# Causal attention layer: projections and splits of the next batch issued eight to ten units earlier, both score products over all 512 columns

### What is the reference?

```python
def _attention(x, wq, wk, wv, wo):
    B, S, _ = x.shape
    q = (x @ wq).reshape(B, S, HEADS, HEAD_DIM).transpose(0, 2, 1, 3)
    k = (x @ wk).reshape(B, S, HEADS, HEAD_DIM).transpose(0, 2, 1, 3)
    v = (x @ wv).reshape(B, S, HEADS, HEAD_DIM).transpose(0, 2, 1, 3)
    q = q * cos + _rotate_half(q) * sin
    k = k * cos + _rotate_half(k) * sin
    scores = jnp.einsum('bhqd,bhkd->bhqk', q, k) * HEAD_DIM ** (-0.5)
    causal = jnp.triu(jnp.ones((S, S), bool), k=1)
    scores = jnp.where(causal, -jnp.inf, scores)
    attn = jax.nn.softmax(scores, axis=-1)
    out = jnp.einsum('bhqk,bhkd->bhqd', attn, v)
    return out.transpose(0, 2, 1, 3).reshape(B, S, EMBED) @ wo

h = x + _attention(_rmsnorm(x, g1), wq, wk, wv, wo)
y = h + _moe(_rmsnorm(h, g2), w_router, wg, wu, wd)
```

### Which lines change?

For the causal layer the places of the transpose, of the four projections, of the rotary products and sums, and of the two splits move from (1, 1) to (2, 10) up to (0, 13) to (1, 15). The stores of both tensors' parts are issued before the third group's row maxima are loaded, and not on both sides of it. Both score products of the causal layer compute all 512 columns; what VectorE and ScalarE read of them stays as it was.

```diff
-SPLIT_AT = {DECAYED: [(1, 6), (1, 9), (2, 2), (2, 6)], CAUSAL: [(1, 12), (2, 7)]}
+SPLIT_AT = {DECAYED: [(1, 6), (1, 9), (2, 2), (2, 6)], CAUSAL: [(1, 6), (1, 12)]}
...
-TURN_AT = {DECAYED: (0, 15), CAUSAL: (1, 1)}
-QUERIES_AT = {DECAYED: (1, 3), CAUSAL: (1, 4)}
+TURN_AT = {DECAYED: (0, 15), CAUSAL: (0, 13)}
+QUERIES_AT = {DECAYED: (1, 3), CAUSAL: (0, 15)}
+KEYS_AT = {DECAYED: (1, 14), CAUSAL: (1, 4)}
...
-                for i in range(n // 2):
+                for i in range(n if kn == CAUSAL else n // 2):
                     store_parts(p, kn, 1 - par, i)
                 if ka:
                     load_max_rows(scored(b, 2, par, ka, kp))
-                for i in range(n // 2, n):
+                for i in range(n if kn == CAUSAL else n // 2, n):
                     store_parts(p, kn, 1 - par, i)
...
-                keys = SEQ if kind == DECAYED else P * (qt + 1)
+                keys = SEQ
                 nc.tensor.matmul(ps[:, 0:keys], head_rows(par, Q_UP, h, TERM_ROWS)[:, P * qt:P * (qt + 1)],
...
-                    nc.tensor.matmul(ps[:, SEQ:2 * SEQ - P * kt], head_rows(par, K_DOWN, h, ROWS)[:, keys],
-                                     head_rows(par, Q_UP, h, ROWS)[:, P * kt:SEQ], start=True, stop=True)\
+                    nc.tensor.matmul(ps[:, SEQ:2 * SEQ], head_rows(par, K_DOWN, h, ROWS)[:, keys],
+                                     head_rows(par, Q_UP, h, ROWS)[:, :], start=True, stop=True)\
                       .then_inc(b_scored, 1)
...
-                        if (g, u) == (1, 8) and kn == CAUSAL:
+                        if (g, u) == (1, 1) and kn == CAUSAL:
                             take_bank(qrot_taken, p - decayed + 1)
...
-                        if (g, u) == (1, 14) and kn:
+                        if (g, u) == KEYS_AT.get(kn):
                             take_bank(k_taken, p + 1)
...
-                        if (g, u) == (2, 2) and kn == CAUSAL:
+                        if (g, u) == (1, 8) and kn == CAUSAL:
                             take_bank(krot_taken, p - decayed + 1)
...
-                            first = SEQ - P * (kt + 1) if kind == DECAYED else SEQ
+                            first = SEQ - P * (kt + 1) if kind == DECAYED else SEQ + P * kt
                             act.wait_ge(b_scored, 64 * nb + UNITS * ng + u + 1)
```

More of the change, by code:

```diff
@@ L709, in body @@
                     for u in range(UNITS):
-                        if (g, u) == (1, 9) and kn == CAUSAL:
+                        if (g, u) == (1, 2) and kn == CAUSAL:
                             dve.wait_ge(qrot_made, p - decayed + 1)
@@ L808, in body @@
                             dve.sem_inc(q_taken, 1)
-                        if (g, u) == (1, 14) and kn == CAUSAL:
+                        if (g, u) == (1, 4) and kn == CAUSAL:
                             dve.wait_ge(k_made, p + 1)
@@ L921, in body @@
                                                         minus_half[:, :], ALU.pow).then_inc(chain_done, 1)
-                        if (g, u) == (1, 9) and kn == CAUSAL:
+                        if (g, u) == (1, 3) and kn == CAUSAL:
                             wait_apart(pool, pool_passed, qrot_taken, p - decayed + 1)
@@ L925, in body @@
                               .then_inc(scaled_ready, 1)
-                        if (g, u) == (2, 3) and kn == CAUSAL:
+                        if (g, u) == (1, 9) and kn == CAUSAL:
                             wait_apart(pool, pool_passed, krot_taken, p - decayed + 1)
```

### What did one profiled run look like?

One profiled execution on the slowest core, in us unless ns is written; L12 is line 12 of the kernel. 1 busy time (PEld: TensorE's weight loads), 2 busy tenths in 40 slices (PEclk: granted clock), 3 DMA queues, 4 the chain that ended last, 5 costly groups with the idle time before them and its releaser, 6 DMA issues. The chain is left out here.

```text
span 2813.4 us, 60471 instructions
## 1 busy us (share of the span) xinstructions
PE 2047.8 (73%) x15467; PEld 897.6 (32%) x15467; DVE 1814.8 (65%) x6236; ACT 1537.5 (55%) x2969; POOL 1231.5 (44%) x2050
## 2 busy tenths in 40 slices
PE   3888888888888888888878788888871111499960
PEld 1233222223323333322222222232221111488850
DVE  3787778787778787666667666666633333466656
ACT  1687777777777776755556555555551111244423
POOL 1354445454445444433334333333323555355556
PEclk9999999999999999977789778888875555699985
DMA  4344434443344444332233322333205000332224
GB/s 115 96 104 106 110 105 126 102 108 105 104 105 104 105 121 98 79 80 62 65 71 90 79 62 65 70 88 76 63 17 173 31 31 29 95 113 94 72 71 143
DMA packets 246413, 248.53 MB, mean 88 GB/s; under 512 B 21750, under 2 KB 216136, under 8 KB 245896
## 3 DMA queue, kind: packets, MB, share of 16 engines
q1 hardware_dynamic: 236968, 225.80, 31.9%
q0 software_dynamic: 9088, 18.89, 2.0%
HBM read 130.95 MB, written 115.20 MB: 87 GB/s over the span
## 5 line engine op out<-in xcount | busy, mean ns | idle before, releaser
L615 ACT ACTIVATE probs<-score_b 128x640 f32<-128x640 f32 (+4 forms) x2048 | 1113.2, 568 | 663.6 <-PE score_b L470 380.2
L742 DVE CUSTOM_DVE_ANT_0 junk<-score_a,decay 128x512 bf16<-128x512 f32 x1024 | 683.5, 686 | 235.2 <-PE score_a L447 217.9
L447 PE MATMUL score_a<-near 48*128 48x512 bf16 (+3 forms) x1552 | 569.1, 379 | 234.9 <-DVE maxima L742 162.7
L488 PE MATMUL heads_sum<-probs,values 128*9 128x256 f32 (+3 forms) x6144 | 567.3, 475 | 0.1
L447 PEld LDWEIGHTS score_a<-near 48*128 48x128 bf16 x1552 | 146.2, 95 | 801.8 <-DVE maxima L742 563.6
L742 DVE CUSTOM_DVE_ANT_0 junk<-score_a,causal 128x128 bf16<-128x128 f32 (+3 forms) x528 | 252.5, 488 | 211.0 <-PE score_a L447 187.0
L470 PE MATMUL score_b<-near 51*128 51x512 bf16 (+3 forms) x1024 | 315.3, 351 | 83.1 <-ACT probs L615 79.8
L868 POOL TENSOR_SCALAR_AFFINE_SELECT probs<-probs 128x512 f32<-128x512 f32 x256 | 163.2, 637 | 444.5 <-ACT probs L615 444.3
L861 POOL TENSOR_SCALAR_AFFINE_SELECT probs<-probs 128x512 f32<-128x512 f32 x256 | 175.6, 686 | 375.1 <-ACT probs L615 375.0
L464 PE MATMUL score_b<-near 51*128 51x128 bf16 (+3 forms) x1024 | 307.5, 309 | 2.9 <-ACT probs L615 1.4
L466 PE MATMUL score_b<-far 51*128 51x512 bf16 (+3 forms) x1024 | 296.3, 304 | 0.0
(11 more groups left out here) (200 smaller groups left out, 3154.3 us busy)
## 6 DMA issues: line engine op xcount, KB each, us to landing
near<-split_terms SPq DMA_DIRECT2D x128, 384.0 KB, 8.1
split_terms<-parts SPq DMA_DIRECT2D x96, 384.0 KB, 3.1
split_terms<-parts SPq DMA_DIRECT2D x96, 256.0 KB, 3.1
far<-split_terms SPq DMA_DIRECT2D x256, 96.0 KB, 2.5
split_terms<-parts SPq DMA_DIRECT2D x96, 128.0 KB, 3.4
rows<-gathered_rows SPq DMA_DIRECT2D x39, 264.0 KB, 2.7
x_in<-in_x SPq DMA_DIRECT2D x32, 256.0 KB, 3.3
rows<-returned_rows SPq DMA_DIRECT2D x32, 256.0 KB, 3.4
```

The costliest lines, as they stand in the source:

```text
L447: nc.tensor.matmul(ps[:, 0:keys], head_rows(par, Q_UP, h, TERM_ROWS)[:, P * qt:P * (qt + 1)], head_rows(par, K_DOWN, h, TERM_ROWS)[:, 0:ke ...
L488: last = nc.tensor.matmul(heads_sum[32 * j:32 * j + HD + 1, first:end], values[par][:, kt, HEADS_PER_GROUP * g + j, :], probs[:, slot, at: ...
L615: nc.scalar.activation(probs[:, u, 0:wide], score_b[u % 2][:, first:first + wide], ACT.Exp).then_inc(b_exped, 1)
L742: nc.vector.tensor_tensor_reduce(out=junk[:, u % 4, 0:keys], in0=ps[:, 0:keys], in1=table, scale=1.0, scalar=NEG, op0=op, op1=ALU.max, acc ...
```

### How long did it take before?

| | |
|---|---|
| median of 3 runs | 2812.63 us (2800.64 to 2815.53) |
| the profiled execution's own time | 2815.17 us |
| its span | 2813.4 us |
| mean granted TensorE clock | 0.849 |
| TensorE / VectorE / ScalarE / GpSimd busy | 73% / 65% / 55% / 44% |

### Faster or slower?

New time over old: 1.0238, so slower.

The changed kernel takes 2872.67 us (median of 4 runs, 2861.94 to 2878.9) against 2809.57 us before in the same comparison: a ratio of 1.0238, 95% interval 1.0191 to 1.0284. It is slower by about 63 us. In the traces the last exponentials of the causal layer end at 2158.2 us, before at 2096.6 us: the loss lies in that layer.

The account below looks back on a forecast made before the run. No engine was taken as full, but TensorE as setting the pace at low clock; batches of 58.7 us would take 51 to 54, 5 to 6 less, so 16 batches save about 90 us: 2725 us, range 2640 to 2840.

Parts of the forecast that it names:

- The wait for the load of the next batch's terms (the near load) vanishes: At the causal layer's batch boundary: loading some eight units sooner, 6 us or more, covers waits of at most 3.7 us.
- this wait is the reason for the lost clock: In the causal layer: low-clock stretches follow the batch boundary, where TensorE waits; without the wait, the reason for them vanishes.
- The added columns cost about 6 us a batch: Wider score products in the causal layer: at most 10 us a batch of TensorE time at full clock, 6 us counted.
- The pace of a full-clock stretch, 45 us a batch: Causal layer: a batch's 322 instructions at the full-clock stretch's pace take about 45 us, before the wider products.
- The rival named: Causal layer: clock still falls after each boundary, columns cost some 8 us a batch less 3 us wait; about 2890 us; slower 0.24.

### Why was the prediction wrong?

The kernel was forecast at 2725 us and takes 2873 us. The main cause: the earlier, closer places of the preparation steps lower TensorE's granted clock in the causal layer. With both score products wide (all 512 columns) and the old places the clock there is 0.92, a batch takes 56.4 us and the kernel 2777 us (ratio to before 0.9918). With the new places, and the new order of stores that comes with them, the clock is 0.83, a batch takes 63.3 us and the kernel 2873 us (1.0238), 3.2% more. Of the 6.9 us a batch, 5.1 are the same TensorE work taking longer and 1.8 are idle time. With both products narrow the new places do the same: the clock goes from 0.83 to 0.65, and the kernel takes 2950 us (1.057).

The steps do not all move by eight to ten units: the transpose moves by four and the second split by eleven, so that transpose to rotated keys takes 11 units and no longer 17. TensorE's waits for the shared PSUM bank and for its users' inputs rise to 5.4 us a batch. The new close spacing with the old start gives 2841 us (1.0128). By these medians the spacing makes up about two thirds of the loss and the early start the rest, but the intervals of 1.0128 and 1.0238 overlap, and the stores' new order is in both.

- **The wait for the load of the next batch's terms (the near load) vanishes: right.** It was about 3 us a batch and is zero. The 28.7 us in five batches that the forecast quotes count every wait twice, on the weight load and on the matmul behind it; its later figures of 3.7 us at most and 3 us a batch are the single waits.
- **That this wait is the reason for the lost clock: this step failed.** The mean clock of the causal layer is 0.83 before and 0.83 after. Of the time at the low level between 1350 and 1900 us, 106 of 189 us began with that load before; with the load's wait gone the low level still takes 184 us. 61 us of them begin with the transpose, which now waits 1.55 us for VectorE's normalised rows, the rest at later waits for ScalarE and GpSimd. In exchange for 2.6 us a batch of waiting for the load, the waits for the bank and its inputs rise from 1.7 to 5.4 us (47 us in 8.7 batches; 12.4 us of them before the transpose, 34.6 us at the other steps).
- **The added columns cost about 6 us a batch: wrong, in sign.** At the old places they cost 1.6 us of TensorE time a batch, and the batch is 1.5 us shorter, since the clock rises from 0.83 to 0.92. At the new places they take 3.1% off by the ratios (1.057 and 2950 us with narrow products, clock 0.65, against 1.0238 and 2873 us with wide ones, 0.83). The forecast priced them by the full-clock rows, and took the clock as something that the schedule alone would set.
- **The pace of a full-clock stretch, 45 us a batch, carried over to all of it: wrong.** Even with the clock at 0.92 a batch takes 56.4 us. That stretch held no batch boundary, and neither the transpose nor the query projections. The sum is also loose: a batch of 51 to 54 us would save 5 to 8 us of 58.7, where the forecast counts 5 to 6.
- **The rival named, a clock that still falls and columns paid at the low level, 2890 us:** near in time and half right. The clock does fall, but the columns are not what is paid.

The Trainium skill, on the page "TensorE: Matmul & The Clock Gate", section "What's actually happening", says that the throttled level is the default and that activity releases it. The runs agree: columns that no later step reads raise the granted clock from 0.83 to 0.92 at the old places and from 0.65 to 0.83 at the new ones.

Left open: the order of the stores was not tried by itself, nor was a schedule that removes the near wait with every step of the chain well apart. What it is at the new places that lowers the clock is not shown. Many low stretches begin right behind a wait of TensorE, but the sum of its waits for the bank and its inputs does not order the runs. With the transpose two units later than in the change it is 5.9 us a batch and not 5.4, yet the clock is 0.87 and the time 2839 us. With the old spacing started two units sooner it is 2.9 us and the near load takes none, against 1.9 us and 2.2 us with wide products at the old places, yet the clock is 0.89 and not 0.92 and the ratio to before 0.9979 and not 0.9918.

### What carries over to other kernels?

Before a chain of dependent steps is moved earlier to remove a wait at its end, look at what each step will meet at its new place: the user of the bank before it, and the engine that makes its input. Where the granted clock swings between its levels, TensorE work cannot be priced at either level; run each half of such a change alone, since here one half gains 0.8%, the other loses 5.7%, and both together lose 2.4%. Columns that nobody reads can pay for themselves, as they do here at both sets of places.

### What did the runs show of the hardware?

Masked-out columns, pure padding, made a kernel faster: 24,576 more columns a batch of TensorE work, and 2777 us in place of 2799 us in the same comparison. The reverse is as striking: with narrow products and the close chain TensorE was busy 471 of 550 us of the causal layer (1350 to 1900 us) at a mean clock of 0.65, 70% of the time at 1.2 GHz. With wide products at the old places it was busy 478.6 of 550 us at a clock of 0.92: the busy share of the profile does not tell which level is granted. There was no long pause either: in the changed kernel TensorE was never idle for as long as 2 us at a time in these 550 us, and was at the low level for a third of them.
